# Splitting the first half-ranking of a product-key gather: one head, then three

**Profiler page.** How to read it: one execution, slowest core, us unless ns; L and a number is a source line. 1 busy time by engine, 2 the same in 40 slices (tenths; PEclk the granted TensorE clock), 3 DMA queues, 4 the chain that set the end, 5 groups by cost and what they waited for, 6 DMA issues and landing times.

```text
span 2875.6 us, 57664 instructions
## 1 busy us (share of the span) xinstructions
PE 1765.7 (61%) x22454; PEld 1359.4 (47%) x22454; DVE 1709.1 (59%) x4672; ACT 1211.2 (42%) x2729; POOL 1968.6 (68%) x2052
## 2 busy tenths in 40 slices
PE   7887867878736885568736885568736873002102
PEld 6656754656525654456535654456525652002001
DVE  1236855875666765666666865765666765573322
ACT  4433644555424553455424653445424551222110
POOL 0003777777777777777777777777777777777775
PEclk9998988989768987789668987789768986555556
DMA  2101231232222222232222222232222212222121
GB/s 104 66 34 55 85 119 51 87 118 87 52 87 86 85 85 55 87 118 87 53 86 86 85 85 55 86 118 86 53 86 86 85 51 55 52 52 52 51 51 36
DMA packets 75612, 215.51 MB, mean 75 GB/s; under 512 B 36425, under 2 KB 37834, under 8 KB 71344
## 3 DMA queue, kind: packets, MB, share of 16 engines
q0 software_dynamic: 65536, 134.35, 18.1%
q1 hardware_dynamic: 7728, 78.59, 7.3%
q10 hardware_dynamic: 2176, 0.52, 0.1%
HBM read 212.80 MB, written 0.52 MB: 74 GB/s over the span
## 4 chain that ended last, share of the span: by engine, by line
POOL 65%; issue 21%; PE 7%; DVE 4%; ACT 1%; DMA 1%; POOLq 0%; SPq 0%; DVEq 0%
POOL ring L1427 65%; PE ps L371 6%; PE ps L374 1%; DMA ring<-in_table,idx 1%; DVE modes L1004 1%; DVE kv L985 1%; ACT ring L829 0%; DVE ring L983 0%; DVE oneh L1219 0%; DVE oneh L1203 0%; DVE oneh L1221 0%; DVE sims L1224 0%; DVE sims L1206 0%; DVE oneh L1201 0%; SPq L349 0%
## 5 line engine op out<-in xcount | busy, mean ns | idle before, releaser
L1427 POOL DMA_INDIRECT ring<-in_table,idx x2048 | 1968.4, 961 | 882.5 <-issue 622.9
L985 DVE TENSOR_REDUCE kv<-ring 128x128 f32<-128x2048 f32 x128 | 464.4, 3636 | 281.0 <-ACT ring L829 277.6
L829 ACT ACTIVATE ring<-ring,wts 128x128 f32<-128x128 f32 x1264 | 376.3, 394 | 563.8 <-DMA ring<-in_table,idx 559.2
L371 PE MATMUL ps<-w_now,mixed 128*48 128x128 f32 x768 | 143.0, 370 | 211.5 <-ACT mixed L736 211.5
L371 PE MATMUL ps<-modes,fw_now 128*32 128x16 f32 x9216 | 125.6, 190 | 208.8 <-DVE modes L1004 187.0
L371 PEld LDWEIGHTS ps<-cst,pixT 128*128 128x128 f32 x2048 | 244.1, 200 | 12.4 <-issue 11.5
L1004 DVE TENSOR_TENSOR modes<-modes,ps 64x576 f32<-64x576 f32 x128 | 148.3, 1159 | 169.8 <-PE ps L371 167.7
L371 PE MATMUL ps<-cst,pixT 128*128 128x96 f32 x2048 | 244.8, 283 | 0.2
L371 PE MATMUL ps<-zxT,cst 128*128 128x512 f32 x512 | 228.3, 599 | 22.0 <-ACT zxT L736 22.0
L371 PEld LDWEIGHTS ps<-w_now,mixed 128*48 128x48 f32 x768 | 127.5, 174 | 220.2 <-ACT mixed L736 214.9
L371 PEld LDWEIGHTS ps<-modes,fw_now 128*32 128x32 f32 x9216 | 108.0, 115 | 252.1 <-DVE modes L1004 218.6
(11 more groups left out here) (184 smaller groups left out, 2848.6 us busy)
## 6 DMA issues: line engine op xcount, KB each, us to landing
fw_now<-in_fw SPq DMA_DIRECT2D x32, 2304.0 KB, 9.7
ring<-in_table,idx POOLq DMA_INDIRECT x2048
cst<-in_const SPq DMA_DIRECT2D x1, 568.5 KB, 3.8
img_in<-in_x SPq DMA_DIRECT2D x8, 64.0 KB
pk_s<-in_pk SPq DMA_DIRECT2D x1, 512.0 KB
out_h<-res ACTq DMA_DIRECT2D x8, 64.0 KB, 2.5
wq_s<-in_wq SPq DMA_DIRECT2D x2, 130.0 KB
w_all<-in_w1s SPq DMA_DIRECT2D x1, 256.0 KB
```

The costliest lines, as they stand in the source:

```text
L371: return nc.tensor.matmul(out_, lhsT, rhs, start=start, stop=stop, **kw)
L829: ins = nc.scalar.activation(rows, rows, ACT.Copy, scale=wts[:, k * K + m:k * K + m + 1])
L985: v.tensor_reduce(kv[:, k * P:(k + 1) * P], strided(ring, slot * K * P, [(1, P), (P, K)]), AX.X, ALU.add).then_inc(slots, 1)
L1427: pool.indirect_dma_start(out=ring[:, o:o + P], out_offset=None, in_=table, in_offset=bass.IndirectOffsetOnAxis(ap=idx[:, k * K + m:k * K ...
```

**Old kernel.**

| quantity | value |
|---|---|
| time, median of 3 runs | 2880.48 us (2875.4 to 2881.7) |
| time of the profiled execution | 2877.43 us, span 2875.6 us |
| busy: GpSimd / PE / VectorE / ScalarE | 1968.6 / 1765.7 / 1709.1 / 1211.2 us |
| gathers (L1427) | 2048, 961 ns each on average |
| GpSimd's idle time ahead of them by "issue" | 622.9 us |
| chain that ended last | GpSimd 65%, issue 21%, PE 7%, VectorE 4% |

**Task.**

```python
sim = jnp.einsum('pbnhd,pkhd->pbnhk', q, pk_keys)          # 2 halves x 8 heads x 64 keys
scores, idx = jax.lax.top_k(sim, 16)                       # 16 best of 64, for each half
index = idx[0][..., :, None] + (idx[1] * 64)[..., None, :]
score = scores[0][..., :, None] + scores[1][..., None, :]
final_scores, pk_idx = jax.lax.top_k(score, 16)            # 16 best of the 256 sums
indices = take_along_axis(index, pk_idx)
w = softmax(final_scores)
k = einsum('bnhk,bnhkd->bnhd', w, keys_table[indices])     # the gather
v = einsum('bnhk,bnhkd->bnhd', w, values_table[indices])
```

**Modification.** The first half of group 0's first tile (heads 0 to 3) is ranked in two calls of `rank_heads`: head 0, then heads 1 to 3. Each call writes its part of `idx` and increments `idx_first`. GpSimd waits for 1 ahead of piece 0 and for 2 ahead of piece 1. `ranks(0, 20)` instead of `ranks(0, 10)` keeps both parts at the start of group 1. The second half, the other tile and the other groups are ranked as before.

```diff
+FIRST = [(0, 1), (1, HE // 2 - 1)]
...
-                    first = Steps(first_seq, RANK_SEQ // 2 - 2, 0)
-                    yield from rank_heads(t, 0, HE // 2, first, idx_first)
-                    first.so_far(dve)
-                    first.close()
-                    yield
+                    for part, (h0, n) in enumerate(FIRST):
+                        first = Steps(first_seq, RANK_SEQ // 2 - 2, part)
+                        yield from rank_heads(t, h0, n, first, idx_first)
+                        first.so_far(dve)
+                        first.close()
+                        yield
                     yield from rank_heads(t, HE // 2, HE // 2, seq, idx_ready)
...
-                    plan = [(lambda: ranks(0, 10), lambda: ranks(0, 5)),
+                    plan = [(lambda: ranks(0, 10 * len(FIRST)), lambda: ranks(0, 5)),
...
                 for k in range(PIECES):
-                    if first and k == 0:
-                        pool.wait_ge(idx_first, 1)
+                    if first and k in (FIRST[0][0], FIRST[1][0]):
+                        pool.wait_ge(idx_first, k + 1)
                     elif k % HE == 0 or first and k == HE // 2:
                         pool.wait_ge(idx_ready, g * 2 + k // HE + 1)
```

**Predicted.** GpSimd's gather stream was taken to bound the kernel, so the end moves with the first gather. 12.9 us earlier, less at most about 1 us given back at group 1, gave 12.5 us off: 2868 us, range 2863 to 2873.5.

**Effect.** Faster: a run takes 0.53% less time than it did.

| | before | after |
|---|---|---|
| time, median | 2881.09 us (6 runs, 2875.4 to 2883.97) | 2866.72 us (6 runs, 2861.61 to 2869.34) |
| ratio, 95% interval | | 0.9947 (0.9933 to 0.9961) |
| profiled execution, span | 2877.43 us, 2875.6 us | 2867.47 us, 2865.7 us |
| first gather, after the start of the ranking | 21.88 us | 9.09 us |

What follows compares the result with a forecast made beforehand.

Steps and rivals of the forecast that it cites:

- Step one: GpSimd's gather stream bounds the kernel: 2048 gathers at about 1.25 us, fixed work behind, so the end moves with the first gather.
- Step two: Half-ranking at the start of group 0: head 0 alone takes 8.7 us instead of 21.6, so gathers start 12.9 us earlier.
- Step three: Split costs some 4.5 us more on VectorE, delaying group 1's indices; at most about 1 us of the gain is given back.
- The rival: Delayed VectorE work sets the pace in following groups: 4.5 us come on top, about 2885 us; chance of slower 0.02.

**Why the prediction was right.**

**The main cause.** GpSimd starts its unbroken stream of 2048 gathers 12.8 us earlier behind the start of the ranking, 9.09 us instead of 21.88, and the end comes earlier with it: the kernel went from 2881.09 to 2866.72 us. With the ranking still in two parts but GpSimd held until both were done, the kernel was 5.2 us slower than before instead of 15.3 us faster.

**Step one, the stream bounds the kernel: it held.** In five traces (the kernel before, the changed one, and three variants of them) no gap between first and last gather is longer than 0.32 us, and from the first gather to the end all five take 2613 to 2621 us, though the first gather lies anywhere between 250.9 and 265.9. The work behind the start of the last gather, which the forecast took as fixed, is 23.7 to 26.1 us of this. With two heads ranked first and then two, the first gather came 8.5 us earlier than before and the kernel gained 8.7 us (5.5 to 11.5).

**Step two, the time of head 0 ranked alone: it held.** Forecast 8.7 us, measured 8.8; heads 1 to 3, forecast 17.3 us, measured 17.25, and their indices were there 3.1 us before the stream wanted them. A quarter of the heads takes 41% of the time because not all operations shrink. One of the six wide ones fell from 1.23 to 0.42 us, but the seven additions that form the candidates took 0.61 us for one head and 0.71 for three, and a conversion 0.17 against 0.19. In the traces a wide operation on two operands (here a comparison) over 256, 768 and 1024 values took 0.42, 0.96 and 1.23 us, that is, a fixed part and about 1 ns for each value. The Trainium skill, "VectorE: DVE Perf Modes", in the section on the TRN2 errata, has for an addition of two float operands of N values the formula (N + 151) / 0.96, in ns; an estimate by it is 0.42, 0.96 and 1.22 us. These rows agree, though they are comparisons and not additions.

**Step three, the price of the split: 4.5 us on VectorE as forecast, and nothing of it in the end.** VectorE took 26.1 us for what took 21.6. The forecast took up to the whole of these 4.5 us as a delay of the indices of group 1 (the next four images), for which the stream would then wait up to 1 us. This did not happen: from the start of the ranking to group 1's indices it took 329.1 us in the profiles of both kernels, and the stream wanted them 3.4 us later than they came. In these profiles most of the delay goes into an idle time of ScalarE: in the kernel before it stood 3.77 us for the rows of a gathered piece at 356.7 us, and in the changed kernel, with the stream earlier and ScalarE's work later, that wait is not there. ScalarE's timeline, of the kernel before:

```profile
351.89 4.78 ACT L829 ACTIVATE ring<-ring,wts 128x128 f32<-128x128 f32 x16
360.44 4.78 ACT L829 ACTIVATE ring<-ring,wts 128x128 f32<-128x128 f32 x16 [3.77 <-DMA ring<-in_table,idx]
```

and of the changed kernel, where both pieces are scaled without a break:

```profile
363.36 9.47 ACT L830 ACTIVATE ring<-ring,wts 128x128 f32<-128x128 f32 x32
```

With the two parts released together, where the stream began 4.5 us later than in the kernel before, that wait is there again, 3.73 us, and group 1's indices came 331.8 us behind the start of the ranking. That nothing at all is left of the delay in the changed kernel's profile seems to be in part chance: with two heads ranked first and then two, the wait is gone too, and yet the indices came after 331.9 us. ScalarE had fallen about 3 us behind in a later stretch, where TensorE's granted clock was 0.74 (497.5 to 517.5 us) against 1.00 in the changed kernel (503.6 to 523.6 us); whether the clock is the cause was not tested. The stream was not held up there either: it wanted them 5.2 us later.

**The rival, that VectorE's work would set the pace.** The forecast drew it from three waits of GpSimd for freed slots (a slot holds a piece of 16 gathers until VectorE has reduced it), 0.9 us in all. That was a misreading: each is 0.3 us, and 0.3 us is the ordinary gap ahead of any gather, so no slot held the stream up at all. With 11.9 us more on VectorE in the kernel before, the time did not change (0.9997, 0.9989 to 1.0006).

**The size.** The forecast was a gain of 12.5 us: a first gather 12.9 us earlier, less a little for the wait in step three, which did not come. The measured gain is 15.3 us with an interval of 11.2 to 19.3, and the 12.8 us by which the traces show the first gather earlier are within it. Whether the other 2.5 us are more than scatter stays open: parts that the change does not touch moved by as much between executions, the start of the ranking by 6.4 us and the stream's own length, from the start of the first gather to the start of the last, by 7.5 us (2588.5 to 2596.0).

**What to carry to other kernels.**

Where one engine runs without a gap from its first item almost to the end of the kernel, work of the other engines beside it that stays ahead of it costs nothing (11.9 us more of it on VectorE did not show), and what stands ahead of the first item counts one for one. The items themselves and the work behind the last one count too; they were not changed here. So hand over the smallest share that keeps the engine busy until the next is ready. The share is sized by two numbers, the time that the consumer lives on it (here 20 us for 16 gathers) and the time that the producer needs for the rest (17.25 us), with the cost of the extra small operations counted in. Then look at the margins further down, which an earlier consumer eats up: here 5.0 us for the first slot and 3.4 us for the next group's indices are left of 22.5 and 16.6 us in the kernel before, so a start earlier by more than that might be held up there (this was not tried).

**What the runs showed of the hardware.**

The start of the ranking, ahead of which the program does the same work in all five kernels, lay between 237.2 and 243.6 us in the five profiled executions. TensorE's granted clock differs over that stretch. Windows of the kernel before, TensorE (stretch, its length, busy time and count, granted clock as a share, DMA share, GB/s):

```profile
170.00:200.00 30.00, 24.43 (x134) 1.00 0.09 37
200.00:235.00 35.00, 28.46 (x215) 0.93 0.00 1
```

and of the changed kernel:

```profile
170.00:200.00 30.00, 24.32 (x134) 0.92 0.18 73
200.00:235.00 35.00, 29.57 (x215) 0.87 0.00 1
```

A share under 1.00 means that the clock was at the lower of its two levels for a part of the stretch. The later start goes with the lower clock, but not with that alone: in the changed kernel's execution ScalarE's first copy of the image came 1.1 us later too (17.67 against 16.60 us), before any of this. In the other three profiles the starts at 237.5, 239.5 and 241.8 us come with shares of 1.00 and 0.93, 0.94 and 0.95, and 0.95 and 0.94 in the two stretches, so the two stretches do not account for the whole difference either. One profile of each kernel thus puts the gain at 9.9 us where 6 runs of each put it at 15.3, and the first gather has to be read from the start of the ranking, not from the start of the kernel.

A gather that takes 0.94 us takes longer, 1.2 to 3.6 us, 28 to 32 times in the 2048, in each of the five executions (32 before, 30 after). Their time beyond 0.94 us adds up to 30 to 34 us of the stream. The profile names no cause for them, and none was tested.
